# A Mamba block with its FFN: GpSimd's two-operation forms, the relu's engine, one copy's engine, and a new order of all lists

**Trace summary.** How to read it: one execution, slowest core, us unless ns; L and a number is a source line. 1 busy time by engine, 2 the same in 40 slices (tenths; PEclk the granted TensorE clock), 3 DMA queues, 4 the chain that set the end, 5 groups by cost and what they waited for, 6 DMA issues and landing times.

```text
span 2568.0 us, 40819 instructions
## 1 busy us (share of the span) xinstructions
PE 2076.4 (81%) x11396; PEld 1305.8 (51%) x11396; DVE 1883.4 (73%) x4722; ACT 1816.8 (71%) x2894; POOL 2315.9 (90%) x2566
## 2 busy tenths in 40 slices
PE   0489888889888888988988888898888889888883
PEld 0345555555555555555555555455555545554442
DVE  2298787778778778777877877787787778778760
ACT  1588777777778777777777777777777777777751
POOL 0757999999999999999999999999999999998877
PEclk9789898899889889988988988998898899889897
DMA  4242322332232233223223322322332232232210
GB/s 100 43 73 38 60 58 42 56 62 45 49 63 54 45 57 60 46 50 62 54 40 62 59 47 51 62 49 45 62 58 43 55 62 45 49 58 53 47 19 9
DMA packets 96304, 134.54 MB, mean 52 GB/s; under 512 B 16781, under 2 KB 92301, under 8 KB 92622
## 3 DMA queue, kind: packets, MB, share of 16 engines
q1 hardware_dynamic: 96078, 131.93, 27.0%
HBM read 71.59 MB, written 58.72 MB: 51 GB/s over the span
## 4 chain that ended last, share of the span: by engine, by line
POOL 36%; issue 23%; DMA 18%; SPq 8%; PE 6%; ACT 4%; DVE 2%; POOLq 1%; ACTq 0%; DVEq 0%
DMA rw<-row_store 17%; POOL kf L963 8%; SPq L305 6%; POOL kr L927 5%; POOL parts L900 5%; POOL rest L887 5%; POOL ot L933 3%; POOL cv L952 3%; PE E L329 3%; POOL parts L894 3%; SPq L280 2%; ACT ll L608 2%; POOL kf L946 1%; ACT parts L610 1%; DVE X L774 1%
## 5 line engine op out<-in xcount | busy, mean ns | idle before, releaser
L774 DVE SCALAR_TENSOR_TENSOR X<-X,bs,ah 128x256 f32<-128x256 f32 (+1 forms) x1728 | 856.1, 532 | 462.5 <-PE X L336 460.4
L531 ACT ACTIVATE dA<-E 128x1024 f32<-128x1024 f32 x512 | 524.2, 1024 | 377.6 <-PE E L329 376.8
L769 DVE TENSOR_TENSOR ah<-X,dA 128x256 f32<-128x256 f32 (+1 forms) x1728 | 743.6, 463 | 16.1 <-PE Y L345 1.3
L329 PE MATMUL E<-rw,selE 96*128 96x512 bf16 x1024 | 334.4, 410 | 307.7 <-DMA rw<-row_store 303.8
L537 ACT ACTIVATE dA<-dA 128x1024 f32<-128x1024 f32 x512 | 526.3, 1056 | 0.0
L946 POOL TENSOR_SCALAR kf<-kf,amp,turn 128x128 f32<-128x128 f32 x512 | 398.2, 794 | 37.0 <-ACT kf L572 37.0
L336 PE MATMUL X<-rw,selX 96*128 96x512 bf16 x1024 | 407.2, 398 | 21.1 <-DVE ah L769 19.7
L980 POOL TENSOR_SCALAR cv<-hs,prm 128x128 f32<-128x128 f32 x1024 | 356.2, 372 | 31.6 <-ACT hs L680 31.0
L353 PEld LDWEIGHTS G<-x1T,wf 128*128 128x128 f32 x2048 | 316.5, 236 | 32.5 <-issue 21.7
L353 PE MATMUL G<-x1T,wf 128*128 128x128 f32 x2048 | 310.2, 317 | 2.3 <-DVE r L832 1.2
L345 PE MATMUL Y<-ah,cz 128*32 128x512 f32 x2048 | 310.8, 706 | 0.4 <-DVE ah L769 0.4
(11 more groups left out here) (142 smaller groups left out, 3520.8 us busy)
## 6 DMA issues: line engine op xcount, KB each, us to landing
row_store<-parts SPq DMA_DIRECT2D x384, 128.0 KB, 2.4
rw<-row_store SPq DMA_DIRECT2D x192, 256.0 KB, 6.5
xn<-in_x SPq DMA_DIRECT2D x256, 32.0 KB
xk<-in_x SPq DMA_DIRECT2D x256, 32.0 KB
out<-ot SPq DMA_DIRECT2D x256, 32.0 KB
wf<-in_w SPq DMA_DIRECT2D x2, 1024.0 KB
rw<-a_parts SPq DMA_DIRECT2D x6, 256.0 KB, 9.6
win<-in_w_in SPq DMA_DIRECT2D x1, 1024.0 KB
```

Of the source, the lines that this page charges most:

```text
L329: last = T.matmul(E[:, I * i:I * (i + 1)], selE[0:ROWS, :], rw[0:ROWS, j.slot(k, 2), strip(t + i), :], start=True, stop=True)
L531: S.activation(pair(j, k, t), E[:, :], ACT.Exp).then_inc(s_p1, 1)
L769: V.tensor_tensor(ah[:, t % ASTEPS, c], X[(t - 1) % 2][:, c], dA[:, step_slot(j, 0, t), c], MUL).then_inc(s_ah, n)
L774: V.scalar_tensor_tensor(X[t % 2][:, c], X[t % 2][:, c], bs[:, j.slot(0, RING), t:t + 1], ah[:, t % ASTEPS, c], MUL, ADD).then_inc(s_h, n)
```

**Timings so far.**

| quantity | value |
|---|---|
| time, median of 3 runs | 2569.18 us (2562.58 to 2571.3) |
| the profiled execution | 2569.76 us, its span 2568.0 us |
| GpSimd (POOL) busy | 2315.9 us, 90% |
| TensorE (PE) busy | 2076.4 us, 81% |
| VectorE (DVE) busy | 1883.4 us, 73% |
| ScalarE (ACT) busy | 1816.8 us, 71% |
| DMA queue q1 | 131.93 MB, 27.0% of 16 engines |
| chain that ended last | POOL 36%, issue 23%, DMA 18%, SPq 8%, PE 6%, ACT 4%, DVE 2% |
| mean granted TensorE clock | 0.9 of full |

**Reference program.**

```python
proj = x @ in_proj_w.T;  hs, gate = proj[..., :I], proj[..., I:]
u  = silu(conv1d_depthwise(hs, conv_w) + conv_b)          # 4 taps
xd = u @ x_proj_w.T
dt, Bm, Cm = rmsnorm(xd[..., :64]), rmsnorm(xd[..., 64:80]), rmsnorm(xd[..., 80:])
dt = softplus(dt @ dt_proj_w.T + dt_proj_b)
h[t] = exp(dt[t] * A) * h[t-1] + dt[t] * u[t] * Bm[t]     # A = -exp(A_log), 1024 steps
y  = (h . Cm + u * D) * silu(gate)
x  = layernorm(x + y @ out_proj_w.T)
hidden = x @ W1 + b1
imag   = w_imag * sin(theta + 0.1 * hidden)
q      = hidden + (cos(theta) * w_real + sin(theta) * w_imag) * imag * 0.1
out    = layernorm(x + relu(q) @ W2 + b2)
```

**Change tried.** Six things change.

- GpSimd's `tensor_scalar` takes only the pairs multiply-multiply and multiply-add. Rounding (add, then subtract, a large constant) becomes two passes. The scaling of the sine adds a negated `turn0`. Both layer norms multiply by `rstd` and add a `shift` = -mean * rstd, which VectorE computes into a new buffer.
- The relu goes from GpSimd to ScalarE.
- The second half of the hidden copy goes from ScalarE (four instructions) to VectorE (one).
- Eight scan steps are done whole instead of five.
- The order of every engine's list is new, and some stages move to a neighbouring iteration: GpSimd does its splits for a tile in one iteration, the row load is issued at the end of an iteration instead of the start of the next one, and the decays are made fewer steps ahead.
- The pipeline has five iterations behind the last tile instead of four.

The core of the diff (moves of unchanged blocks are left out):

```diff
-AHEAD, BEHIND = 8, 4
+AHEAD, BEHIND = 8, 5
-WHOLE = (0, 4, 13, 14, 15)
+WHOLE = (2, 3, 4, 5, 6, 7, 14, 15)
...
+        shift = sb("shift", [P, 2])
...
-                if j.on(1):
-                    slot = j.slot(1, 2)
-                    sp_.wait_ge(s_xb, j.count(-1, TS))
+                if j.on(2):
+                    slot = j.slot(2, 2)
+                    sp_.wait_ge(s_xb, j.count(0, TS))
                     sp_.sem_inc(s_passed, 1)
-                    sp_.wait_ge(m_pw, j.count(1, 16 * 6))
+                    sp_.wait_ge(m_pw, j.count(2, 16 * 6))
...
+                    if t == 12 and j.on(-3):
+                        act.wait_ge(s_q, j.count(-3))
+                        S.activation(kf[:, :, :], kf[:, :, :], ACT.Relu).then_inc(s_act, 1)
...
-            def hidden_copy(j, k):
-                act.wait_ge(s_hm, j.count(k, 2))
-                act.wait_ge(s_q, j.count(k - 2))
-                for m in range(4, MF):
-                    last = S.activation(hid[:, j.slot(k, 2), m, :], G1[:, P * (m - 4):P * (m - 3)], ACT.Identity,
-                                        bias=zb[:, m:m + 1])
-                last.then_inc(s_hidB, 1)
...
+            setup(V.tensor_scalar(turn0[:, :], turn0[:, :], -1.0, None, MUL))
...
+                if t == 10 and j.on(-2):
+                    dve.wait_ge(s_hm, j.count(-2, 2))
+                    dve.wait_ge(s_q, j.count(-4))
+                    hidden_half(j, -2, 1).then_inc(s_hidB, 1)
...
+            def shifts(j, k):
+                if j.static + k < -AHEAD:
+                    return
+                dve.wait_ge(s_rstd, rounds(j, k))
+                V.scalar_tensor_tensor(shift[:, :], var[:, 0:3:2], -1.0, rstd[:, 0:2], MUL, MUL).then_inc(s_shift, 1)
+
+            def hidden_half(j, k, half):
+                blocks = slice(MF // 2 * half, MF // 2 * (half + 1))
+                return V.tensor_tensor(hid[:, j.slot(k, 2), blocks, :], G1[:, :].rearrange("p (m c) -> p m c", c=P),
+                                       zb[:, blocks].rearrange("p (m a) -> p m a", a=1).to_broadcast([P, MF // 2, P]), ADD)
...
-                    G.tensor_scalar(flat(kr[:, :, :]), flat(hid[:, j.slot(-2, 2), :, :]), ROUND, ROUND, ADD, SUB).then_inc(s_k, 1)
+                    G.tensor_scalar(flat(kr[:, :, :]), flat(hid[:, j.slot(-1, 2), :, :]), 1.0, ROUND, MUL, ADD).then_inc(s_k, 1)
...
+                    G.tensor_scalar(flat(kr[:, :, :]), flat(kr[:, :, :]), 1.0, -ROUND, MUL, ADD).then_inc(s_k, 1)
...
-                        last = G.tensor_scalar(kf[:, m, :], kf[:, m, :], amp[:, m:m + 1], turn0[:, m:m + 1], MUL, SUB)
+                        last = G.tensor_scalar(kf[:, m, :], kf[:, m, :], amp[:, m:m + 1], turn0[:, m:m + 1], MUL, ADD)
...
-                    G.tensor_scalar(x1[:, :], r1[:, :], var[:, 0:1], rstd[:, 0:1], SUB, MUL).then_inc(s_x1, 1)
+                    G.tensor_scalar(x1[:, :], r1[:, :], rstd[:, 0:1], shift[:, 0:1], MUL, ADD).then_inc(s_x1, 1)
...
-                    G.tensor_scalar(ot[:, slot, :], r2[:, slot, :], var[:, 2:3], rstd[:, 1:2], SUB, MUL).then_inc(s_ln2, 1)
+                    G.tensor_scalar(ot[:, slot, :], r2[:, slot, :], rstd[:, 1:2], shift[:, 1:2], MUL, ADD).then_inc(s_ln2, 1)
...
-                    G.tensor_scalar(flat(kf[:, :, :]), flat(kf[:, :, :]), 0.0, 1.0, MAX, MUL).then_inc(s_act, 1)
```

More of the change, by code:

```diff
@@ L243, in mamba_ffn_kernel @@
         s_q2 = sem("ln2_chain")
+        s_shift = sem("ln_shifts")
         s_passed = sem("passed")
@@ L271, in _, with store_parts @@
                                   a_parts[:, q:q + 1, :].to_broadcast([N, TS, I])).then_inc(m_rows0, 16)
-            def body(j):
-                if j.on(1):
-                    slot = j.slot(1, 2)
-                    sp_.wait_ge(s_xb, j.count(-1, TS))
-                    sp_.sem_inc(s_passed, 1)
-                    sp_.wait_ge(m_pw, j.count(1, 16 * 6))
-                    for q in range(3):
-                        sp_.dma_start(rw[32 * q + N:32 * q + 2 * N, slot, :, :],
-                                      row_store[slot, q].rearrange("v b t i -> (v b) t i")).then_inc(m_rows[slot], 16)
+            def store_parts(j, k, i):
+                sp_.wait_ge((s_sl, s_sx)[i], j.count(k, SPLITS))
+                for q in range(3):
+                    sp_.dma_start(row_store[j.slot(k, 2), q, i].rearrange("b s i -> s b i"),
+                                  parts[:, i, q, :]).then_inc(m_pw, 16)
+            def body(j):
+                if j.on(-5):
+                    sp_.wait_ge(s_ln2, j.count(-5))
+                    slot = j.slot(-5, 2)
+                    for g in range(4):
+                        sp_.dma_start(out_t[bass.ds(j.tile(-5), 1), :, g, :, :].rearrange("n h b c -> (n h) b c"),
+                                      ot[32 * g:32 * (g + 1), slot, :]).then_inc(m_out[slot], 16)
                 if j.on(7):
@@ L287, in body @@
                                       .rearrange("n h b c -> (n h) b c")).then_inc(m_xn[slot], 16)
-                if j.on(2):
-                    sp_.wait_ge(s_r1, j.count(-2))
-                    slot = j.slot(2, RING)
+                if j.on(3):
+                    sp_.wait_ge(s_r1, j.count(-1))
+                    slot = j.slot(3, RING)
                     for g in range(4):
-                        sp_.dma_start(xk[32 * g:32 * (g + 1), slot, :], x_t[bass.ds(j.tile(2), 1), :, g, :, :]
+                        sp_.dma_start(xk[32 * g:32 * (g + 1), slot, :], x_t[bass.ds(j.tile(3), 1), :, g, :, :]
                                       .rearrange("n h b c -> (n h) b c")).then_inc(m_xk[slot], 16)
                 if j.on(2):
+                    store_parts(j, 2, 0)
+                if j.on(2):
+                    store_parts(j, 2, 1)
+                if j.on(2):
                     slot = j.slot(2, 2)
[L296 to L306, removed]
+                    sp_.wait_ge(s_xb, j.count(0, TS))
+                    sp_.sem_inc(s_passed, 1)
+                    sp_.wait_ge(m_pw, j.count(2, 16 * 6))
+                    for q in range(3):
+                        sp_.dma_start(rw[32 * q + N:32 * q + 2 * N, slot, :, :],
+                                      row_store[slot, q].rearrange("v b t i -> (v b) t i")).then_inc(m_rows[slot], 16)
             iterations(sp_, body)
@@ L372, in body @@
                 for t in range(TS):
[L373 to L380, removed]
+                    if t == 1 and j.on(-1):
+                        c_products(j, -1, 3)
+                    if t == 2 and j.on(-4):
+                        ffn_down(j, -4, (5, 6))
+                    if t == 8 and j.on(-2):
+                        pe.wait_ge(s_hidA, j.count(-2))
+                        up(G1[:, 0:2 * P], wf1, 0, 4, 6, x1T)
                     if t == 9 and j.on(0):
[L382 to L385, removed]
+                        pe.wait_ge(s_cbp, j.count(0))
+                        T.matmul(Y[:, :], cbp[:, :], xt[:, j.slot(0, RING), :], start=False, stop=False).then_inc(s_cbm, 1)
+                    if t == 12 and j.on(-1):
                         pe.wait_ge(s_vTe, j.count(-1))
                         out_proj(j, -1, (0, 1))
[L388 to L397, removed]
                     if t < TS - 1 and j.on(0):
@@ L421, in body @@
                         last.then_inc(s_x1T, 1)
+                    if t == 2 and j.on(0):
+                        exponents(j, 0, 10)
+                    if t == 2 and j.on(2):
+                        pe.wait_ge(s_l, j.count(2))
+                        pe.wait_ge(s_dtn, j.count(2))
+                        pe.wait_ge(s_xkTe, min_tile(j, 0, 1))
+                        T.transpose(G0[:, 256:384], lc[:, :], ident)
+                        T.transpose(G0[0:R, 128:256], dtn[:, :], ident)
+                        T.matmul(G0[:, 384:384 + TS], lb[:, :], steps[:, :], start=True, stop=True).then_inc(s_fs, 1)
                     if t == 2 and j.on(-4):
                         ffn_down(j, -4, (7,))
-                    if t == 2 and j.on(2):
-                        pe.wait_ge(s_fse, j.count(2))
-                        T.matmul(G0[:, :], dtT[:, :], wdt[:, :], start=True, stop=True).then_inc(s_dtp, 1)
                     if t == 3 and j.on(0):
@@ L430, in body @@
                         T.matmul(G2[:, :], xkT[:, 0, :], win[:, 0, I:2 * I], start=True, stop=False)
-                    if t == 4 and j.on(-2):
+                    if t == 3 and j.on(0):
+                        exponents(j, 0, 12)
+                    if t == 3 and j.on(2):
+                        pe.wait_ge(s_fse, j.count(2))
+                        T.matmul(G0[:, :], dtT[:, :], wdt[:, :], start=True, stop=True).then_inc(s_dtp, 1)
+                    if t == 4 and j.on(0):
+                        T.matmul(G2[:, :], xkT[:, 1, :], win[:, 1, I:2 * I], start=False, stop=True).then_inc(s_gate, 1)
+                    if t == 4 and j.on(0):
+                        pe.wait_ge(s_v, j.count(-1))
+                        c_products(j, 0, 0)
```

(166 more changed lines are left out.)

193 lines of the change are left out of this document (47 added, 146 removed).

**Effect.** Run time went down by 19.6%.

The kernel after takes 2065.09 us (median of 4 runs, 2064.2 to 2066.6) beside 2569.73 us for the kernel before (4 runs in the same comparison). The ratio is 0.8041, with a 95% interval of 0.8025 to 0.8057: some 504 us, a fifth of the time, are gone.

A forecast was written before the change was run, and what follows sets the result against it. GpSimd, busy 2316 of 2568 us, was taken to bound the kernel; relieved of 560 us, it leaves the end to VectorE and TensorE. On VectorE's path 2569 - 460 + 44 + 67 = 2220 us, range 2110 to 2390.

The forecast's parts named there:

- what the forms cost: On GpSimd: multiply-multiply over 128x128 takes 372 ns, multiply-subtract 794 ns; multiply-add was supposed as quick as multiply-multiply.
- 233 us for the relu: On GpSimd: the relu pass leaves the engine, taking 233 us from it.
- 216 for the scaling: On GpSimd: 512 scalings save 422 ns each, 216 us, if multiply-add is as quick as multiply-multiply.
- 111 for the rounding: On GpSimd: two passes of an estimated 0.96 us replace one of 3655 ns, saving about 111 us.
- The trade on ScalarE: On ScalarE: it gives a copy and takes the relu, an even trade.
- which waits end: GpSimd no longer sets the end, VectorE and TensorE do; VectorE loses most of its 460 us of waiting.
- VectorE's 460 us of waiting: VectorE's scan waits 460 us for TensorE's spreading, because GpSimd gives out the split parts late; most of it goes.
- the sum on VectorE: From 2569 us, take 460 of VectorE's waiting, add 44 for the hidden copy and 67 for remaining waits: 2220 us.
- the reserve: 67 us left for waits that do not vanish, because TensorE is 81% busy and works in order.
- three more undivided scan steps: On VectorE: they and the shift for the norms about cancel.
- The rival that was named: On GpSimd: multiply-add costs what multiply-subtract does, second rounding pass (234 us) eats the relu's 233; about 2600 us; slower 0.06.

**Why the forecast was right in its direction and too small in its size.**

**The main cause: GpSimd had too much to do, and the change took 574 us of busy time from it (2315.9 to 1742.2 us).** The moves of work alone (GpSimd's cheap pairs, the relu to ScalarE, the second hidden copy to VectorE), with every list in its old order, brought the kernel from 2572.5 to 2164.35 us: 408 of the 504 us. The new order alone, with the eight whole scan steps and VectorE's copy but with GpSimd's old work, brought 17 us (2555.55 beside 2572.5), and none of them per tile: 37.55 us, beside 37.56. Once GpSimd is relieved, the new order and the whole steps are worth the other 100 us (2164.35 to 2065.09).

**Right: what the forms cost.** The forecast took from the profile that a two-operation pass of multiply-multiply (372 ns over 128x128) is cheap and others (794 ns) are dear, and supposed that multiply-add is of the cheap kind (the price was not in the old profile). It nearly is: 451 ns for the scaling, 1050 ns for a rounding pass over 1024 columns, for which 960 ns had been estimated. The terms were 233 us for the relu, 216 for the scaling and 111 for the rounding; measured were 233, 176 and 100 us, and 85 us more from the two norms, which had been left out of the sum. GpSimd's other passes took some 20 us more than before. The trade on ScalarE, a copy given and the relu taken, was even as forecast (busy 1816.8 and 1816.9 us).

**Right: which waits end.** The forecast said that GpSimd would no longer set the end, and that VectorE's 460 us of waiting for TensorE's spreading hang on GpSimd's late products. The wait fell to 21.6 us, and to 39.9 us when only the work was moved.

**Wrong: the sum on VectorE, 2569 - 460 + 44 + 67 = 2220 us.** It took VectorE's wait for the spreading away, added the second hidden copy and put 67 us back as a reserve. From end to end VectorE's time is its busy and its idle time, so the sum can be checked term by term:

| VectorE, us | before | after | change | forecast |
|---|---|---|---|---|
| busy | 1883.4 | 1866.2 | -17 | +44 |
| idle | 684.6 | 197.3 | -487 | -393 |
| span | 2568.0 | 2063.5 | -504 | -349 |

The idle term was mis-sized by 94 us. The forecast looked at one wait, 460.4 us, and put 67 us back for waits that would stay or come anew. Of that one wait 439 us went, and the other waits together lost 48 us more. One new wait came, of the norms' shift for ScalarE's `rstd` (55.5 us, 11 times), but others fell by more than that, so the reserve was not needed.

The busy term was mis-sized by 61 us. The second hidden copy did come, at 43 us. But the three more undivided scan steps were said to cancel against the norms' shift, and they do not. The two groups of scan instructions, before and then after, with the new group of the shift:

```profile
L774 DVE SCALAR_TENSOR_TENSOR X<-X,bs,ah 128x256 f32<-128x256 f32 (+1 forms) x1728 | 856.1, 532 | 462.5 <-PE X L336 460.4
L769 DVE TENSOR_TENSOR ah<-X,dA 128x256 f32<-128x256 f32 (+1 forms) x1728 | 743.6, 463 | 16.1 <-PE Y L345 1.3
```

```profile
L774 DVE SCALAR_TENSOR_TENSOR X<-X,bs,ah 128x256 f32<-128x256 f32 (+1 forms) x1536 | 834.1, 573 | 37.1 <-PE X L342 21.6
L769 DVE TENSOR_TENSOR ah<-X,dA 128x256 f32<-128x256 f32 (+1 forms) x1536 | 731.2, 503 | 20.7 <-ACT dA L543 3.3
...
L860 DVE SCALAR_TENSOR_TENSOR shift<-var,rstd 128x2 f32<-128x2 f32 x76 | 13.3, 175 | 55.5 <-ACT rstd L560 55.5
```

The scan fell from 1599.7 to 1565.3 us, the shift cost 13.3 us, and the scaled B matrix `lb` fell from 40.6 to 22.9 us. With the copy these make +4 us. The other 21 us down to -17 are overlap: successive instructions of VectorE overlap in the trace, and the sum of all its groups exceeds its busy time by some 219 us before and 240 us after. With the five whole steps of before put back into the finished kernel it took 30 us more. That is the one term here that a run of its own has priced.

**Wrong: TensorE as a reason for the reserve.** The forecast kept 67 us because TensorE was 81% busy, which counts its 2076.4 us as work. Part of them was not: in the tiles looked at, behind an idle stretch of 5 us, the granted clock was 0.50 for over 5 us, and the same matmuls took up to twice as long. Without the stretch the clock is 1.00 in the steady part, and the same 11396 matmuls are busy for 1922.7 us, 154 us less. Per tile this is 32.1 us before (341.13 of 400, at 37.6 us a tile) and 29.4 us after (398.78 of 400, at 29.45). Sixty-four tiles of 32.1 us and the 162 us that the kernel before spends beyond its 64 tiles (2568.0 - 64 x 37.6) would have made some 2215 us, about what was forecast, though the forecast was not reckoned so.

How much of the 504 us is owed to the clock by itself is open. With five unused matmuls per tile put into the old kernel to keep TensorE busy, the idle stretch moved and the kernel took 2634 us. But in a tile of that run in which the clock stayed at 1.00, 37.0 us passed from the first spreading to that of the next tile, beside 37.6 in the old kernel. By that one tile the low clock was in the main a consequence of GpSimd's late rows. That the full clock counts once TensorE itself sets the time, as after the change, is argued and not shown.

**What sets the time now.** TensorE is busy in 398.78 of 400 us and VectorE in 390.38. An added matmul of 0.86 us per tile cost 35 us of a possible 55, and VectorE's three divided steps cost 30 us, so both lists are close to the limit. Of the 100 us that lie behind the moves of work some 30 are the whole steps, priced in the new order. ScalarE's logarithms put ahead of the first decays, tried in the old order with the moves made, are worth 11. The remaining 60 us were not taken apart. What the profiles show is that VectorE's list is also shorter in the new order: it is busy 1928.9 us with the moves alone and 1866.2 us after the whole change, 63 us less, of which the whole steps are 28 (1894.1 us with the old ones).

**The rival that was named, multiply-add as slow as multiply-subtract and some 2600 us, did not occur.** Its own case, slow forms with the relu on ScalarE, was not run. With the old forms and also the relu back on GpSimd, in the new order, the kernel took 2555.55 us: without the relief of GpSimd the rest of the change is worth 17 us.

**What to carry to other kernels.**

Compare the durations of one instruction over its pairs of operations before taking a slow engine's list as given: here the same shape cost 372 or 794 ns, and two passes of a cheap pair cost 2.1 us where one pass of a dear pair cost 3.66. Price a reordering only after the full engine is relieved: here it brought 17 us before the relief and 100, whole steps included, after it. Do not take TensorE's busy time as its floor when it stalls in every tile; look at its granted clock in small windows behind the stall, and sum idle time over all waits of the engine that will set the end, not over the largest one.

**What the runs showed of the hardware that was not expected.**

The pair of operations sets what GpSimd's `tensor_scalar` costs on float32, at the same shape and the same kind of operands: over 128x1024, 3655 ns for add-subtract and 3637 ns for maximum-multiply, 1050 ns for multiply-add.

A VectorE instruction can take several times its usual time, and the profile calls all of it busy. `lb`, 128x128, has a median of 594 ns in the kernel before and 3076 ns when the new order runs with GpSimd's old work, from 390 to 3083 ns in that run. Its instance at 1221.18 us there, and GpSimd's list beside it:

```profile
1221.18 3.08 DVE L847 SCALAR_TENSOR_TENSOR lb<-xd,rstd,maskB 128x128 f32<-128x128 f32 x1
```

```profile
1221.26 1.16 POOL L889 TENSOR_TENSOR rest<-xt,parts 128x512 f32<-128x512 f32 x1
1222.38 1.16 POOL L902 TENSOR_TENSOR parts<-rest,parts 128x512 bf16<-128x512 f32 x1
1223.50 0.62 POOL L896 TENSOR_SCALAR parts<-rest 128x512 bf16<-128x512 f32 x1
1224.21 1.15 POOL L902 TENSOR_TENSOR parts<-rest,parts 128x512 bf16<-128x512 f32 x1
```

It begins just ahead of two `TENSOR_TENSOR` passes of GpSimd and ends at 1224.26, 0.7 us behind the second. In the run with the moves of work and the logarithms ahead, the instance at 1047.96 us meets one such pass (1048.00 to 1049.16) and takes 1.35 us, while the one at 1016.79 runs beside `TENSOR_SCALAR` passes only and takes 0.34.

The Trainium skill, "GPSIMD Engine Reference", section "2. Architecture", says that GpSimd's physical read and write ports to SBUF are shared with VectorE. These instances fit it; no run here tested it. In the run with GpSimd's old work the long ones cost VectorE some 2.5 us per tile: `lb` has a mean of 2812 ns there, beside 358 ns in the kernel after.
